# Ten of 26 embedding tables kept on chip in place of eight, with plain fp32 matmuls in layers 1 and 2

## What was changed

Two tables of 1,250 rows are kept on chip as well. A table of 1,000 rows is 8 chunks of 125 rows, one of 1,250 is 10. 16 tables are left to gather, in four groups of four. The parts that layers 1 and 2 were split into, and the splitting, are gone; each of their matmuls is one of plain fp32. One-hot columns are built in units of 2 chunks with ten buffers, in place of 4 chunks with four. Order and loads at the start are laid out anew, and `odd` ends with two look-ups of the next half.

```diff
-KEPT = 8
-CHUNKS, VROWS = 8, 125
-UNIT = 4
-UNITS = CHUNKS // UNIT
-HOTS = 4
+
+VROWS = 125
+CHUNKS = [8] * 8 + [10] * 2
+KEPT = len(CHUNKS)
+CHUNK_AT = [sum(CHUNKS[:n]) for n in range(KEPT + 1)]
+UNIT = 2
+UNITS = CHUNK_AT[KEPT] // UNIT
+HOTS = 10
 PAIRS = KEPT // 2
 IDS = 3
+SIZES = sorted(set(CHUNKS))
+ROW_NO_AT = {n: sum(SIZES[:i]) for i, n in enumerate(SIZES)}
...
 def feat_turns():
-    order = [("pair", 0, 0)]
-    for t in range(TILES):
+    order = [("tile", 0, n) for n in range(TURNS)] + [("pair", 0, 0), ("pair", 0, 1)]
+    for n in range(TURNS):
+        order += [("tile", 1, n)]
+        if n + 2 < PAIRS:
+            order += [("pair", 0, n + 2)]
+    order += [("pair", 1, 0), ("pair", 1, 1)]
+    for t in range(2, TILES):
         h = t // 2
         if t % 2 == 0:
-            order += [("tile", t, 0), ("pair", h, 1), ("tile", t, 1), ("pair", h, 2), ("tile", t, 2),
-                      ("tile", t, 3), ("pair", h, 3), ("tile", t, 4)]
+            order += [("tile", t, 0), ("pair", h, 2), ("tile", t, 1), ("pair", h, 3), ("tile", t, 2),
+                      ("tile", t, 3), ("pair", h, 4)]
         else:
             order += [("tile", t, n) for n in range(TURNS)]
             if h + 1 < HALVES:
-                order.append(("pair", h + 1, 0))
+                order += [("pair", h + 1, 0), ("pair", h + 1, 1)]
     return {x: n for n, x in enumerate(order)}
+
+
+def units_before(h, n):
+
+    return UNITS * h + CHUNK_AT[n] // UNIT
...
-        zp_hi = sb("zp_hi", [P, ZP_CHUNKS, HALF], F32R)
-        zp_lo, zp = zip(*[lo(f"zp_lo{i}", [P, ZP_CHUNKS, HALF]) for i in range(2)])
-        w1_hi = sb("w1_hi", [P, ZP_CHUNKS, HID1], F32R)
-        w1_lo, w1_sb = lo("w1_lo", [P, ZP_CHUNKS, HID1])
-        w2_hi = sb("w2_hi", [P, HID1 // P, HID2], F32R)
-        w2_lo, w2_sb = lo("w2_lo", [P, HID1 // P, HID2])
+        zp = [sb(f"zp{i}", [P, ZP_CHUNKS, HALF]) for i in range(2)]
+        w1_sb = sb("w1_sb", [P, ZP_CHUNKS, HID1])
+        w2_sb = sb("w2_sb", [P, HID1 // P, HID2])
         w3_sb = sb("w3_sb", [P, HID2 // P])
         b1_sb = sb("b1_sb", [P, HID1 // P])
         b2_sb = sb("b2_sb", [P, HID2 // P])
-        hid1_hi = sb("hid1_hi", [P, HID1 // P, HALF], F32R)
-        hid1_lo, hid1 = lo("hid1_lo", [P, HID1 // P, HALF])
+        hid1 = sb("hid1", [P, HID1 // P, HALF])
...
                 if at >= IDS:
 
-                    sp.wait_ge(hot_built, 2 * UNITS * (at - IDS + 1))
+                    sp.wait_ge(hot_built, units_before((at - IDS) // PAIRS, 2 * ((at - IDS) % PAIRS) + 2))
...
             sp.dma_start(ids_now[:].rearrange("p t f -> p (t f)"), ids_gathered).then_inc(ids_landed, 16)
-            load_ids_row(0, 0)
-            for n in range(KEPT):
-                load_table(n)
-                if n < IDS - 1:
-                    load_ids_row(0, n + 1)
+            for p in range(PAIRS):
+                load_ids_row(0, p)
+                load_table(2 * p)
+                load_table(2 * p + 1)
             load_dense(0)
             sp.dma_start(w1_sb[:], w1).then_inc(weights_landed, 16)
             sp.dma_start(w2_sb[:], w2.rearrange("(k p) m -> p k m", p=P)).then_inc(weights_landed, 16)
             sp.dma_start(w3_sb[:], w3).then_inc(biases_landed, 16)
             sp.dma_start(b1_sb[:], b1).then_inc(biases_landed, 16)
             sp.dma_start(b2_sb[:], b2).then_inc(biases_landed, 16)
-            load_ids_row(0, 3)
             for t in range(TILES + 2):
                 h = t // 2
+                if t % 2 == 0 and 0 < h < HALVES:
+                    load_ids_row(h, 4)
                 if t >= 2:
                     pack(t - 2)
                 if t % 2 == 0 and h + 1 < HALVES:
                     load_ids_row(h + 1, 0)
                 if t % 2 == 1 and h + 1 < HALVES:
-                    for p in range(1, PAIRS):
+                    for p in range(1, 4):
                         load_ids_row(h + 1, p)
                     load_dense(h + 1)
...
-            def split_matmuls(at, w_hi, w_lo, x_hi, x_lo, n):
+            def layer1(h, n):
+                if h < 0:
+                    return
+                at = OUTS * h + n
+                if n == 0:
+                    for t in (2 * h, 2 * h + 1):
+                        pe.wait_ge(packed[t % 4], PACK * (t // 4 + 1))
+                    pe.wait_ge(packed_dense[h % 2], 16 * (h // 2 + 1))
+                    if h == 0:
+                        pe.wait_ge(weights_landed, 16 * 2)
                 if at >= 2:
                     pe.wait_ge(mlp_copied, at - 1)
                 for c in range(ZP_CHUNKS):
-                    for k, (w, x) in enumerate([(w_hi, x_hi), (w_hi, x_lo), (w_lo, x_hi)]):
-                        mm = nc.tensor.matmul(ps_mlp[at % 2][:, 0:HALF], w[:, c, n * P:(n + 1) * P], x[:, c, :],
-                                              start=(c == 0 and k == 0), stop=(c == ZP_CHUNKS - 1 and k == 2))
+                    mm = nc.tensor.matmul(ps_mlp[at % 2][:, 0:HALF], w1_sb[:, c, n * P:(n + 1) * P], zp[h % 2][:, c, :],
+                                          start=(c == 0), stop=(c == ZP_CHUNKS - 1))
                 mm.then_inc(mlp_done, 1)
-
-            def layer1(h, n):
-                if h < 0:
-                    return
-                if n == 0:
-                    pe.wait_ge(zp_lo_ready, h + 1)
-                    if h == 0:
-                        pe.wait_ge(weights_split, 2)
-                split_matmuls(OUTS * h + n, w1_hi, w1_lo, zp_hi, zp_lo[h % 2], n)
 
             def layer2(h, n):
                 if h < 0:
                     return
-                if n == 0:
-                    pe.wait_ge(hid1_lo_ready, HID1 // P * (h + 1))
-                split_matmuls(OUTS * h + HID1 // P + n, w2_hi, w2_lo, hid1_hi, hid1_lo, n)
+                at = OUTS * h + HID1 // P + n
+                pe.wait_ge(mlp_copied, at - 1)
+                for c in range(HID1 // P):
+                    if n == 0:
+                        pe.wait_ge(mlp_copied, OUTS * h + c + 1)
+                    mm = nc.tensor.matmul(ps_mlp[at % 2][:, 0:HALF], w2_sb[:, c, n * P:(n + 1) * P], hid1[:, c, :],
+                                          start=(c == 0), stop=(c == HID1 // P - 1))
+                mm.then_inc(mlp_done, 1)
 
...
                 turn(t, 0)
                 products(t - 1, 0)
-                look_up(h, 1)
+                look_up(h, 2)
                 turn(t, 1)
                 products(t - 1, 1)
-                look_up(h, 2)
+                look_up(h, 3)
                 turn(t, 2)
                 layer2(h - 3, 0)
                 products(t - 1, 2)
                 layer2(h - 3, 1)
                 turn(t, 3)
-                look_up(h, 3)
+                look_up(h, 4)
                 products(t - 1, 3)
                 layer3(h - 3)
-                turn(t, 4)
 
             def odd(t):
                 h = t // 2
@@ -340,12 +353,23 @@
                     turn(t, b)
                     products(t - 1, b)
                     layer1(h - 2, b)
-                turn(t, 4)
                 look_up(h + 1, 0)
+                look_up(h + 1, 1)
 
             pe.wait_ge(ident_ready, 1)
+            for n in range(TURNS):
+                turn(0, n)
             look_up(0, 0)
-            for t in range(0, TILES, 2):
+            look_up(0, 1)
+            for n in range(TURNS):
+                turn(1, n)
+                if n + 2 < PAIRS:
+                    look_up(0, n + 2)
+            for b in range(BATCHES):
+                products(0, b)
+            look_up(1, 0)
+            look_up(1, 1)
+            for t in range(2, TILES, 2):
                 even(t)
                 odd(t + 1)
             late = HALVES - 3
@@ -355,18 +379,13 @@
             layer2(late, 1)
             products(TILES - 1, 2)
             layer3(late)
-            layer1(late + 1, 0)
             products(TILES - 1, 3)
-            for n in range(1, HID1 // P):
-                layer1(late + 1, n)
-            layer2(late + 1, 0)
-            layer2(late + 1, 1)
-            layer3(late + 1)
-            for n in range(HID1 // P):
-                layer1(late + 2, n)
-            layer2(late + 2, 0)
-            layer2(late + 2, 1)
-            layer3(late + 2)
+            for h in (late + 1, late + 2):
+                for n in range(HID1 // P):
+                    layer1(h, n)
+                layer2(h, 0)
+                layer2(h, 1)
+                layer3(h)
...
-            def split_zp(h):
-                if h < 0:
-                    return
-                if h >= 1:
-                    act.wait_ge(mlp_done, OUTS * (h - 1) + HID1 // P)
-                for t in (2 * h, 2 * h + 1):
-                    act.wait_ge(packed[t % 4], PACK * (t // 4 + 1))
-                act.wait_ge(packed_dense[h % 2], 16 * (h // 2 + 1))
-                copy(zp_hi[:], zp[h % 2][:]).then_inc(zp_hi_ready, 1)
-
...
-                act.wait_ge(mlp_copied, at + 1)
```

(192 more changed lines are left out.)

2 lines of the change are left out of this document (removed).

## The program it belongs to

```python
e = jnp.stack([tbl_0[ids[:, 0]], ..., tbl_25[ids[:, 25]]], axis=1)      # 2048 x 26 x 128
combined = jnp.concatenate([e, r_dense_x[:, None, :]], axis=1)
interact = jnp.einsum('bfd,bgd->bfg', combined, combined)
h = jnp.concatenate([interact[:, _TRIU_I, _TRIU_J], r_dense_x], axis=1)
h = jnp.maximum(h @ W_top1 + b_top1, 0.0)                               # 479 x 512
h = jnp.maximum(h @ W_top2 + b_top2, 0.0)                               # 512 x 256
y = h @ W_top3                                                          # 256 x 1
```

## Where the time went without the edit

| | |
|---|---|
| time, median of 3 runs | 453.53 us (451.24 to 455.05) |
| time of the profiled execution | 455.07 us |
| its span | 453.4 us |
| TensorE matmuls busy | 374.0 us (82%) |
| GpSimd busy | 285.2 us (63%) |
| VectorE busy | 252.1 us (56%) |
| ScalarE busy | 197.4 us (44%) |
| mean granted TensorE clock | 0.936 of full speed |

### One profiled run, no edit

How to read it: one execution, slowest core, us unless ns; L and a number is a source line. 1 busy time by engine, 2 the same in 40 slices (tenths; PEclk the granted TensorE clock), 3 DMA queues, 4 the chain that set the end, 5 groups by cost and what they waited for, 6 DMA issues and landing times.

```text
span 453.4 us, 7868 instructions
## 1 busy us (share of the span) xinstructions
PE 374.0 (82%) x2944; PEld 361.0 (80%) x2944; DVE 252.1 (56%) x718; ACT 197.4 (44%) x379; POOL 285.2 (63%) x294
## 2 busy tenths in 40 slices
PE   0366227699769997999999998999999969998966
PEld 0356226699769997998999898989898969998955
DVE  4365054596755685457485746764876448333221
ACT  1133405344533464355645562456345623565433
POOL 6764516777777777777777777777777777610000
PEclk9987758899998999799999998999999979999999
DMA  4548540432254126312661245113621571110000
GB/s 123 160 148 207 164 84 24 100 77 69 74 122 115 54 74 147 90 53 61 77 167 54 61 79 165 52 54 85 155 65 54 84 146 54 51 29 24 10 16 2
DMA packets 30053, 38.86 MB, mean 86 GB/s; under 512 B 7248, under 2 KB 24280, under 8 KB 29888
## 3 DMA queue, kind: packets, MB, share of 16 engines
q1 hardware_dynamic: 20784, 19.46, 19.9%
q0 software_dynamic: 9216, 18.89, 14.7%
q10 hardware_dynamic: 16, 0.01, 0.0%
HBM read 35.18 MB, written 0.01 MB: 78 GB/s over the span
## 4 chain that ended last, share of the span: by engine, by line
PE 35%; POOL 26%; SPq 12%; DMA 10%; issue 10%; DVE 3%; ACT 2%; ACTq 0%
POOL rows L219 26%; PE ps_gram L278 13%; PE ps_feat L255 12%; DMA rows<-in_tbl,ids_now 8%; PE ps_mlp L287 6%; SPq L160 6%; PE ps_feat L237 3%; DMA ids_row<-in_ids_kept 2%; DVE hot L555 2%; SPq L192 2%; SPq L180 1%; PE ps_mlp L315 1%; SPq L166 1%; SPq L194 1%; ACT feat L396 1%
## 5 line engine op out<-in xcount | busy, mean ns | idle before, releaser
L219 POOL DMA_INDIRECT rows<-in_tbl,ids_now x288 | 284.5, 988 | 113.6 <-issue 84.1
L555 DVE TENSOR_SCALAR hot<-ids_row,row_no 125x256 fp32r<-125x256 int32 x512 | 157.6, 382 | 24.4 <-DMA ids_row<-in_ids_kept 18.9
L255 PE MATMUL ps_feat<-hot,table_hi 125*128 125x256 f32 x512 | 135.1, 301 | 42.1 <-DVE table_lo L541 37.1
L278 PE MATMUL ps_gram<-feat 128*128 128x108 f32 x1024 | 134.8, 289 | 13.8 <-ACT feat L396 8.4
L278 PEld LDWEIGHTS ps_gram<-feat 128*128 128x128 f32 x1024 | 129.4, 205 | 16.3 <-ACT feat L396 10.5
L255 PEld LDWEIGHTS ps_feat<-hot,table_hi 125*128 125x128 f32 x512 | 103.4, 202 | 43.8 <-issue 36.3
L255 PE MATMUL ps_feat<-hot,table_lo 125*128 125x256 f32 x512 | 131.5, 294 | 0.0
L380 DVE COPY z<-ps_gram 32x208 f32<-32x208 f32 x128 | 46.9, 366 | 104.8 <-PE ps_gram L278 101.2
L255 PEld LDWEIGHTS ps_feat<-hot,table_lo 125*128 125x128 f32 x512 | 103.6, 202 | 0.0
L396 ACT COPY feat<-ps_feat 128x512 f32<-128x512 f32 (+1 forms) x80 | 76.0, 975 | 16.9 <-PE ps_feat L237 15.5
L380 ACT COPY z<-ps_gram 32x208 f32<-32x208 f32 x128 | 41.7, 326 | 63.0 <-PE ps_gram L278 60.5
(11 more groups left out here) (31 smaller groups left out, 199.2 us busy)
## 6 DMA issues: line engine op xcount, KB each, us to landing
ids_row<-in_ids_kept SPq DMA_DIRECT2D x32, 256.0 KB, 8.3
rows<-in_tbl,ids_now POOLq DMA_INDIRECT x288
table_lo_before<-in_tbl SPq DMA_DIRECT2D x8, 500.0 KB
dense<-in_dense_t SPq DMA_DIRECT2D x8, 128.0 KB
w_lo_before<-in_w SPq DMA_DIRECT2D x1, 1024.0 KB, 9.8
zp_lo_before<-in_dense_t SPq DMA_DIRECT2D x8, 128.0 KB
zp_lo_before<-z SPq DMA_DIRECT2D x16, 39.0 KB
zp_lo_before<-z SPq DMA_DIRECT2D x16, 36.0 KB
```

Of the source, the lines that this page charges most:

```text
L219: nc.gpsimd.indirect_dma_start(rows[:, f, :], None, gathered[f], bass.IndirectOffsetOnAxis(ap=ids_now[:, t, f:f + 1], axis=0),).then_inc(r ...
L255: mm = nc.tensor.matmul(ps_feat[at % 2][:, k * HALF:(k + 1) * HALF], part[:, n, ch, :], hot[0:VROWS, u % HOTS, c, :], start=(ch == 0 and p ...
L278: mm = nc.tensor.matmul(ps_gram[at % 2][:, c, 0:4 * F], four, four.rearrange("d (j f) -> d j f", f=FPAD)[:, :, 0:F], start=True, stop=True)
L555: op = nc.vector.tensor_scalar(hot[0:VROWS, u % HOTS, c, :], ids_row[0:VROWS, at % IDS, n % 2, :], row_no[0:VROWS, ch:ch + 1], None, ALU.i ...
```

## On the chip

Slower: a run takes 1.9% more time than it did.

The changed kernel takes 460.08 us (459.52 to 463.47, 10 runs) against 451.89 us of the kernel before on the same chips; the ratio is 1.0193, 95% interval 1.0158 to 1.0228. It is slower by 1.9%. The profiled execution has a span of 461.4 us, 8.0 us more than before.

A forecast was written before the change was run, and what follows sets the result against it. TensorE was to bound the tile pairs at 50 to 51 us: +13 us over four pairs, -14 us at the start, the rest about unchanged, sum about -1 us, giving 452 us, range 441 to 463.

The forecast's parts named there:

- who sets the pace: Per tile pair from the seventh tile: GpSimd's gathers fall from 46 to 41 us, so TensorE, at 50 to 51, sets pace.
- the pair: Tiles 6 to 14: dearer look-ups and layers make each pair 50 to 51 us, +3.3 us each, +13 over four.
- the start, the step that turned the sign: Up to tile 2: new load order and no weight splitting let it begin at 80 us, -14 us.
- the end: From tile 14 on: stays near 83 us, with layers dearer but splitting no longer between them.
- The slower case named beforehand: Two more tables and fifth id row hold the head at 94 us; dearer TensorE paid fully: 466 us; chance 0.25.

## Looking back

### Why the prediction was wrong about the direction

**The main cause.** The 16 tiles of 128 samples are worked in pairs; the first products of tile 2 mark the end of the start. The change puts the two tables' look-ups and dearer layers on TensorE, which then is busy in every microsecond of the main part (49.38 of 49.38 us in a pair of tiles) and sets a pace of 49.4 us a pair where 47.2 us had been; four pairs make +8.7 us, and the profiled execution became 8.0 us longer. The end gave 3.8 us back. The start, which was to pay for the dearer pairs, gave nothing: tile 2 began at 97.1 us in place of 94.6, and at 94.0 in another execution with the same start. That the pairs are TensorE's work was shown by taking work off it alone: without 20 look-up matmuls per pair the pair fell to 47.0 us and the kernel to 446.81 us, and without 4 plain matmuls of layer 1 in each pair the pair fell to 47.65 us and the kernel to 448.24 us. That the start could have paid was shown by loading each table in two transfers, of 112 and 13 partitions: with the pairs still at 49.4 us, the kernel took 452.12 us, 1.0010 times the kernel before.

**Right: who sets the pace.** The prediction said that GpSimd's 36 gathers (46 us) and TensorE's work (43 to 44 us) lay close together in a pair, and that with 32 gathers TensorE would be the limit. GpSimd went from 26% of the chain to 3%. Plain layers with eight tables ran at 46.1 us a pair (ratio 0.9893 to the kernel before), ten tables with layers as cheap as before at 47.65 us (0.9911), both parts in full at 49.4 us (1.0193).

**Right mechanism, size off: the pair.** It forecast 50 to 51 us per pair, +13 us over four; 49.4 and +8.7 were measured. The plain matmul was taken from layer 3, 0.97 us for two, as 0.48 us; in layers 1 and 2 it took 1.75 us for four, 0.44 us, so that the 24 of a pair are 10.5 us and not 11.6. Transposes took 0.44 us for four, 3.5 us for the 32 left and by that price 4.0 for the 36 of before, the low end of the 4 to 5 us that had been estimated.

**Wrong: the start, the step that turned the sign.** It said that tile 2 would begin at 80 us in place of 94.6, -14 us, because transposes run first, id rows come between the tables and no weights are split. This was one estimate without terms. One part of it was real: with eight tables and plain layers, where no weights are split, tile 2 began 7.6 us sooner. But what the two tables themselves add to the start was put at nothing in the sum. They add 72 look-up matmuls before tile 2 (232 in place of 160), 8.6 us at 0.12 us each, and two loads of 625 KB. The id rows were taken to be what held the start, since one of them was the last to land before the change; that row was issued last, behind eight tables and the weights. With ten tables the tables are last: the two added ones were issued at 38.5 and 39.1 us, when the second pair of tables' one-hot columns was built, and landed at 63.7 and 71.2 us. TensorE then idled 10.3 us and ran the next 40 matmuls in 7.46 us in place of 4.80.

The loads were slow, and the data of each landed in only five parts. Issuing the tables ahead of the id rows made an id row last (468.01 us); a second queue for the two tables, or the weights out of the way, moved tile 2 to 92.6 and 90.0 us (ratios 1.0143 and 1.0106). Only a different cut of the table transfers, landing in 16 and 13 parts, moved it to 84.3 us; even then VectorE's splitting of the last tables held the start, and the forecast 80 us was not reached in any run.

**Wrong by a little: the end.** It was to stay near 83 us and fell to 79.5. The prediction named both sides, dearer layers and no splitting, and took them to cancel; with eight tables and plain layers the end took 80.7 us, so the missing splitting is worth more than the dearer layers cost.

**The slower case named beforehand** had its condition right (two more tables hold the start) and its time, 466 us, too high, because the pairs and the end came out cheaper than forecast. A chance of 0.25 for slower was too little: the gain of 14 us was the only large term on the other side, and unlike the prices of the matmuls it was an estimate that no duration of a table's transfer stood behind.

### What to carry to other kernels

Where two engines lie within a few per cent of each other, work moved from one to the other has to be priced as a sum on the receiving engine, with everything else that the change puts there: here plain layers with eight tables won 1%, ten tables with layers held at their old price won 1%, and the two in full lost 2%. The pair of tiles was forecast to within 2 us from the matmuls' distances; the start was off by 17, with no duration of a table's load behind it. A gain at the start has to be worked out from the landing time of the last transfer that the start needs and from the work that the change adds there. When transfers land late while the DMA engines are half idle, the way that one transfer is cut is worth trying before order and queues: in this kernel it moved tile 2 by 10 to 13 us, where queue and order moved it by 7 at most or the wrong way. The transfer that is seen to land last may be last only because it was issued last.

### What the runs showed of the hardware

- With tables loaded in single transfers of 125 partitions the DMA engines were busy 0.56 of the first 20 us; with the same bytes, each table in transfers of 112 and 13 partitions, 0.91, and tile 2 began 12.8 us sooner (9.7 against another execution with the uncut loads). The Trainium skill, page "DMA: Bandwidth & Descriptors", section "Why a DMA increments its semaphore by 16 and not by 1", says that a transfer runs on the largest number of engines up to 16 that divides the outer size of both sides, which would be 5 for 125 partitions, 16 for 112 and 13 for 13. The traces agree: the table's semaphore rose five times as the data of an uncut load landed, and 16 and 13 times for the two loads of the cut one. What a second load for each table brings by itself, without a better cut, was not run.
- A plain fp32 matmul of 256 columns took 0.44 us (1.75 us for four) and an fp32r one 0.12 us (1.45 us for twelve), a factor of 3.6, so that plain fp32 costs more than the three-part split of before (0.36 us). The Trainium skill, page "FP8 and Floating Point Precision", section "TensorE Precision Notes", has true fp32 as 4 passes through the array; the trace comes near that.
- TensorE came out of its wait of 10.3 us at the lower clock: of the 40 matmuls behind it those up to 78.5 us lie 0.21 us apart, at a granted clock of 0.50 (1.2 GHz), and the rest 0.12 us, so that the 40 took 7.46 us where 4.80 us is their time in the main part. The clock was low before that wait too: the last look-ups ahead of it, at 59.7 to 61.2 us, also lie 0.21 us apart, behind waits of 2.8 and 5.5 us.
